# Routed experts of a perceiver layer: the down product from high and low parts in three rounded passes

## What was changed

The routed tiles' w2 is split into a high part (w2h, rounded by ScalarE) and a low part (w2l, subtracted by GpSimd), a half of the tile's rows at a time and with one buffer for each half. The turned activations are split likewise (hidTh by ScalarE's copy, hidTl by a VectorE subtraction from PSUM). The down product becomes three rounded passes. GpSimd's list for tile i has the low parts of tile i-2 between the load of w1 and the load of w2. ScalarE rounds the second half of the tile before at the start of a tile, and the tile's first half in the tile's second half. The shared tiles stay in full float. `back` shares the memory of `rows`, and some semaphores are merged.

```diff
         hid = sbuf("hid", [P, 2, HR // 2])
-        hidT = sbuf("hidT", [P, 2, HR // 2])
-        back = sbuf("back", [P, TT, 2, D])
+        hidT = sbuf("hidT", [P, 2, HS // 2])
+        hidTh = sbuf("hidTh", [P, 2, HR // 2], F32R)
+        hidTl = sbuf("hidTl", [P, 2, HR // 2], F32R)
+        w2h = [sbuf(f"w2h_{half}", [P, HR // P // 2, D], F32R) for half in range(2)]
+        w2l = [sbuf(f"w2l_{half}", [P, HR // P // 2, D], F32R) for half in range(2)]
...
+        back = rows[:, :, :, 0:D]
...
+            def lower_w2(t):
+
+                for half in range(2):
+                    pool.wait_ge(high_done, w2_highs(t, half))
+                    if t:
+                        pool.wait_ge(down_done, 2 * (TT + t - 1) + half + 1)
+                    pool.tensor_tensor(w2l[half][:, :, :], w2_part(w2[t % BUFS], half), w2h[half][:, :, :].bitcast(F32),
+                                       ALU.subtract).then_inc(w2_low, 1)
+
...
             for i in range(RTILES):
                 for m, (w, used) in enumerate(((w1, values_done), (w2, down_done))):
+                    if m and i >= 2:
+                        lower_w2(i - 2)
                     if i >= BUFS:
                         pool.wait_ge(used, 2 * (TT + i - BUFS + 1))
                     pool.indirect_dma_start(w[i % BUFS][:, :], None, d[("we1", "we2")[m]][:, :],
@@ -1882,6 +1913,8 @@
                 if i >= BUFS:
                     put_rows(i - BUFS)
             for i in range(RTILES - BUFS, RTILES):
+                if i >= RTILES - 2:
+                    lower_w2(i)
                 put_rows(i)
 
...
-                    weights = w2[b][:, :].rearrange("p (c n) -> p c n", c=HR // P)
+                    passes = [(hidTh, w2h[half]), (hidTl, w2h[half]), (hidTh, w2l[half])]
                     biases = sel[:, bass.ds(T - TT, 1), :].rearrange("p a s -> p (a s)")
                 if half == 0:
-                    if kind == "routed":
-                        pe.wait_ge(w_loaded[1][b], (turn + 1) * 16)
                     if not known(T, 1):
                         pe.wait_ge(y_taken, T)
                     nc.tensor.matmul(ps_y[:, 0:D], biases, f["biases"][:, 2 * HR:2 * HR + D], start=True, stop=False)
                 pe.wait_ge(hidT_ready, q + 1)
+                if kind == "routed":
+                    pe.wait_ge(w2_low, (T - TT) * 2 + half + 1)
                 for c in range(chunks):
-                    ins = nc.tensor.matmul(ps_y[:, 0:D], hidT[:, half, c * P:(c + 1) * P],
-                                           weights[:, half * chunks + c, :], start=False,
-                                           stop=(half == 1 and c == chunks - 1))
+                    for i, (rows, part) in enumerate(passes):
+                        ins = nc.tensor.matmul(ps_y[:, 0:D], rows[:, half, c * P:(c + 1) * P], part[:, c, :], start=False,
+                                               stop=(half == 1 and c == chunks - 1 and i == len(passes) - 1))
                 ins.then_inc(down_done, 1)
...
                     act.wait_ge(down_done, q - 1)
-                nc.scalar.copy(hidT[:, half, 0:w], ps_h[half][:, 0:w]).then_inc(hidT_ready, 1)
+                if kind == "shared":
+                    nc.scalar.copy(hidT[:, half, 0:w], ps_h[half][:, 0:w]).then_inc(hidT_ready, 1)
+                else:
+                    nc.scalar.copy(hidTh[:, half, 0:w], ps_h[half][:, 0:w]).then_inc(hid_high, 1)
+
+            def raise_w2(T, turn, b, half):
+
+                act.wait_ge(w_loaded[1][b], (turn + 1) * 16)
+                if not known(T, TT + 1):
+                    act.wait_ge(down_done, 2 * (T - 1) + half + 1)
+                nc.scalar.copy(w2h[half][:, :, :], w2_part(w2[b], half)).then_inc(high_done, 1)
...
                 after = next_tile(kind, T, turn, b)
                 for half in range(2):
                     if kind == "routed" and half == 0:
+                        if not known(T, TT + 1):
+                            raise_w2(*behind(kind, T, turn, b, 0, 2)[1:4], 1)
                         split_high(T, turn, b, 1)
-                    elif after and half == 1:
-                        split_high(*after, 0)
+                    elif half == 1:
+                        if after:
+                            split_high(*after, 0)
+                        if kind == "routed":
+                            raise_w2(T, turn, b, 0)
                     gelu(kind, T, turn, b, half)
                     if not known(T * 2 + half, 1):
                         take_turned(*behind(kind, T, turn, b, half, 1))
                     if after and half == 0:
...
             def tail():
+                raise_w2(TT + RTILES - 1, RTILES // BUFS - 1, BUFS - 1, 1)
                 take_turned("routed", TT + RTILES - 1, RTILES // BUFS - 1, BUFS - 1, 1)
...
+            def take_hidden_low(kind, T, turn, b, half):
+                if kind == "routed":
+                    dve.wait_ge(hid_high, (T - TT) * 2 + half + 1)
+                    nc.vector.tensor_tensor(hidTl[:, half, :], ps_h[half][:, 0:HR // 2], hidTh[:, half, :].bitcast(F32),
+                                            ALU.subtract).then_inc(hidT_ready, 1)
...
@@ -2140,10 +2195,13 @@
                 if kind == "routed":
                     split_low(T, turn, b, 1)
                 multiply(kind, T, turn, b, 0)
+                if kind == "routed":
+                    take_hidden_low(*behind(kind, T, turn, b, 0, 1))
                 if after:
                     take_x_low(*after)
                     split_low(*after, 0)
                 multiply(kind, T, turn, b, 1)
+                take_hidden_low(kind, T, turn, b, 0)
                 if not known(T, 1):
...
             def tail():
+                take_hidden_low("routed", TT + RTILES - 1, RTILES // BUFS - 1, BUFS - 1, 1)
                 take_y("routed", TT + RTILES - 1, RTILES // BUFS - 1, BUFS - 1)
```

More of the change, by code:

```diff
@@ L1738, in experts @@
         chain = sem("e_chain")
-        diff_ready, ex_ready = sem("e_diff_ready"), sem("e_ex_ready")
-        taken_ready, rank_ready, mine_ready = sem("e_taken_ready"), sem("e_rank_ready"), sem("e_mine_ready")
-        owner_ready, slot_ready, sel_ready = sem("e_owner_ready"), sem("e_slot_ready"), sem("e_sel_ready")
+        chosen, ex_ready = sem("e_chosen"), sem("e_ex_ready")
+        DIFF, TAKEN = 1, 2
+        rank_ready, sel_ready = sem("e_rank_ready"), sem("e_sel_ready")
+        assigned = sem("e_assigned")
+        SLOT, OWNER, MINE = 1, 2, 3
+        hid_high, w2_low = sem("e_hid_high"), sem("e_w2_low")
         scattered = sem("e_scattered")
@@ L1800, in next_tile, with w2_part, w1_highs, w2_highs @@
             return T + 1, (turn if b < BUFS - 1 else turn + 1), (b + 1) % BUFS
+        def w2_part(w, half):
+            return w[:, :].rearrange("p (h c n) -> p h c n", h=2, n=D)[:, half, :, :]
+        def w1_highs(T, half):
+            t = T - TT
+            return half + 1 if known(t, 1) else 4 * t + 2 if half else 4 * t - 1
+        def w2_highs(t, half):
+            return 4 * t + half + (4 if t + 1 < RTILES else 3)
         def columns(w, half):
@@ L1864, in _ @@
             pool.wait_ge(f["slots_cleared"], 16)
-            pool.wait_ge(slot_ready, 1)
+            pool.wait_ge(assigned, SLOT)
             for t in range(TT):
@@ L1871, in _ @@
                                             rows[:, t, i, :], None).then_inc(scattered, 16)
-            pool.wait_ge(owner_ready, 1)
+            pool.wait_ge(assigned, OWNER)
             for i in range(RTILES):
                 for m, (w, used) in enumerate(((w1, values_done), (w2, down_done))):
+                    if m and i >= 2:
+                        lower_w2(i - 2)
                     if i >= BUFS:
@@ L1927, in down @@
                 if kind == "shared":
-                    weights, biases = f["ws2"][:, :, :], f["sel_shared"][:, :]
+                    passes, biases = [(hidT, f["ws2"][:, chunks * half:chunks * (half + 1), :])], f["sel_shared"][:, :]
                 else:
-                    weights = w2[b][:, :].rearrange("p (c n) -> p c n", c=HR // P)
+                    passes = [(hidTh, w2h[half]), (hidTl, w2h[half]), (hidTh, w2l[half])]
                     biases = sel[:, bass.ds(T - TT, 1), :].rearrange("p a s -> p (a s)")
                 if half == 0:
-                    if kind == "routed":
-                        pe.wait_ge(w_loaded[1][b], (turn + 1) * 16)
                     if not known(T, 1):
@@ L1968, in count @@
             def count():
-                pe.wait_ge(taken_ready, 1)
+                pe.wait_ge(chosen, TAKEN)
                 nc.tensor.matmul(ps_r, f["before"][:, :], f["taken"][:, :, :].rearrange("p t e -> p (t e)"),
@@ L2028, in one @@
                 if kind == "shared" and T == 1:
-                    act.wait_ge(mine_ready, 1)
+                    act.wait_ge(assigned, MINE)
                     nc.scalar.copy(sel[:, :, :], mine[:, :].unsqueeze(2).broadcast_to([96, RTILES, P]))\
@@ L2033, in tail @@
```

(15 more changed lines are left out.)

## The program it belongs to

```python
def _geglu(h):
    a, g = jnp.split(h, 2, axis=-1)
    return a * jax.nn.gelu(g, approximate=False)
...
D, E, HS, HR, TAU = 256, 12, 512, 768, 1.5
ys = _geglu(xf @ Ws1 + bs1) @ Ws2 + bs2
logits = (xf @ Wr + br) / TAU
top_val, top_idx = jax.lax.top_k(logits, 2)
top_w = jax.nn.softmax(top_val, axis=-1)
w = jnp.einsum('nke,nk->ne', onehot, top_w)
h = jnp.einsum('nd,edh->enh', xf, We1) + be1[:, None, :]
act = _geglu(h)
yE = jnp.einsum('enh,ehd->end', act, We2) + be2[:, None, :]   # the down product
yr = jnp.einsum('end,ne->nd', yE, w)
```

## Baseline

| what | value |
|---|---|
| measured time, median of 3 | 1485.78 us |
| the profiled execution's own time, its span | 1481.52 us, 1479.8 us |
| granted TensorE clock, mean | 0.988 |
| busy in the span: PE, VectorE, ScalarE, GpSimd | 88%, 82%, 69%, 74% |
| w1l subtraction, VectorE, 128x1536 | 1757 ns, x54 |
| w1h rounding, ScalarE, 128x1536 | 1480 ns, x54 |
| down product, one instruction, 128x256 | 379 ns, x324 |
| hidT copy, ScalarE, 128x384 from PSUM | 480 ns, x54 |
| gated product, VectorE, 128x384 from PSUM | 556 ns, x54 |
| issue of a weight load, GpSimd | 947 ns, x54 |
| issue of a put, GpSimd | 1719 ns, x27 |
| weight load, issue to landing, min / median / max | 4.9 / 7.4 / 16.1 us |

### Its profile

One profiled execution on the slowest core, in us unless ns is written; L12 is line 12 of the kernel. 1 busy time (PEld: TensorE's weight loads), 2 busy tenths in 40 slices (PEclk: granted clock), 3 DMA queues, 4 the chain that ended last, 5 costly groups with the idle time before them and its releaser, 6 DMA issues. The chain is left out here.

```text
span 1479.8 us, 37283 instructions
## 1 busy us (share of the span) xinstructions
PE 1298.5 (88%) x14432; PEld 998.6 (67%) x14432; DVE 1220.2 (82%) x1682; ACT 1026.5 (69%) x2143; POOL 1101.0 (74%) x1093
## 2 busy tenths in 40 slices
PE   6799999999999999878777777777777899999995
PEld 5689888888888888754333333333333788888884
DVE  4699999999999999968799999999999536666664
ACT  5566667666666666528799999999997235655652
POOL 1798989898989898736599999999998251434441
PEclk9999999999999999999999999999999899999998
DMA  4115232111111110018650200200000036989983
GB/s 138 52 48 137 53 86 54 39 48 45 47 46 47 43 51 17 2 30 209 123 107 9 49 1 1 50 1 1 2 2 1 1 146 239 307 309 303 313 313 131
DMA packets 106873, 133.16 MB, mean 90 GB/s; under 512 B 43274, under 2 KB 97617, under 8 KB 103256
## 3 DMA queue, kind: packets, MB, share of 16 engines
q1 hardware_dynamic: 96872, 61.61, 17.2%
q0 software_dynamic: 9840, 69.36, 13.3%
HBM read 110.47 MB, written 14.49 MB: 84 GB/s over the span
## 5 line engine op out<-in xcount | busy, mean ns | idle before, releaser
L587 POOL TENSOR_TENSOR half<-prob 128x512 f32<-128x512 f32 x208 | 265.8, 1278 | 61.8 <-ACT prob L624 55.0
L1416 DVE TENSOR_TENSOR state<-ps_u,state 128x1024 f32<-128x1024 f32 x252 | 297.4, 1220 | 7.1 <-POOL state L1279 3.2
L742 DVE TENSOR_REDUCE mx<-ps_s 128x16 fp32r<-128x1024 f32 x208 | 244.2, 1216 | 12.5 <-PE ps_s L676 12.5
L1374 PE MATMUL ps_y<-state,cz 128*32 128x256 f32 x2048 | 247.5, 384 | 1.8 <-DVE zs L1396 1.0
L619 ACT ACTIVATE prob<-ps_s 128x512 f32<-128x512 f32 x208 | 125.5, 603 | 146.4 <-PE ps_s L685 146.4
L1374 PEld LDWEIGHTS ps_y<-state,cz 128*32 128x32 f32 x2048 | 109.0, 110 | 105.8 <-issue 29.4
L1356 PE MATMUL ps_u<-x_rows,b_diag 48*128 48x256 bf16 x1024 | 78.1, 272 | 109.0 <-DVE state L1416 105.7
L1295 ACT ACTIVATE ps_a<-A,dt 128x256 f32<-128x256 f32 x378 | 160.2, 464 | 10.7 <-DVE state L1412 10.6
L592 POOL TENSOR_TENSOR quarter<-half 128x256 f32<-128x256 f32 x208 | 153.9, 740 | 16.3
L1356 PEld LDWEIGHTS ps_u<-x_rows,b_diag 48*128 48x128 bf16 x1024 | 39.8, 94 | 172.4 <-DVE state L1416 157.3
L1879 POOL DMA_INDIRECT w<-in_we_dram,weight_row x54 | 51.2, 947 | 134.0 <-PE e_ps_y L1940 106.2
(11 more groups left out here) (265 smaller groups left out, 3532.5 us busy)
## 6 DMA issues: line engine op xcount, KB each, us to landing
raw<-in_ctxT_dram SPq DMA_DIRECT2D x80, 268.0 KB, 2.8
x_rows<-ssm_x SPq DMA_DIRECT2D x96, 64.0 KB
raw<-in_ctxT_dram SPq DMA_DIRECT2D x16, 261.0 KB, 2.7
b_diag<-blank SPq DMA_DIRECT2D x2, 2048.0 KB, 9.1
slot_rows<-blank SPq DMA_DIRECT2D x1, 3483.0 KB, 17.2
xg<-slot_rows SPq DMA_DIRECT2D x27, 128.0 KB, 5.1
ssm_x<-xp SPq DMA_DIRECT2D x6, 384.0 KB, 3.4
back<-y_slots SPq DMA_DIRECT2D x8, 256.0 KB, 4.7
```

What stands on the lines that cost most here:

```text
L587: pool.tensor_tensor(half[:, :, :, :], prob[:, both, heads, 0:L // 2], prob[:, both, heads, L // 2:L], ALU.add)\
L742: nc.vector.tensor_reduce(mx[:, u % 2, :], ps_s[u % 2][:, :, :].rearrange("p r (x l) -> p (r x) l", l=L), AX_X, ALU.max, negate=True).then ...
L1374: ins = nc.tensor.matmul(ps_y[g][col:col + 32, HALF * hh:HALF * (hh + 1)], m["cz"][:, quad % 2, c0:c0 + 32], state[:, g, hh, n, :], start= ...
L1416: nc.vector.tensor_tensor(h, flat(ps_u[k % 2][:, :, :]), h, ALU.add).then_inc(state_ready, 1)
```

## Measured

Slower: a run takes 2.6% more time than it did.

The kernel takes 1522.62 us (median of 8 runs, 1521.54 to 1529.65) against 1485.42 us (median of 8) before: 37.2 us more, a ratio of 1.0262 with a 95% interval of 1.0244 to 1.0281. The profiled execution after took 1523.04 us, with a span of 1521.3 us.

A forecast was written before the change was run, and what follows sets the result against it. TensorE, busy without a gap, was taken as today's bound; its saving of some 0.4 us a tile against later weight loads gave 8.8 us a tile, about 0.3 more, +7 us with the tail: 1491 us, range 1474 to 1512.

The forecast's parts named there:

- slower the likeliest side: Whole kernel: chance 0.58 that the change makes it slower, against 0.32 faster and 0.10 within 0.2%.
- The gain on TensorE: Routed down product: nine rounded matmuls replace six full-float instructions, about 1.1 us a half for 1.3, at most 11 us saved.
- The late loads: GpSimd's list, routed stage: w2 and w1 loads go out about 2.7 us later against slack below 1 us, near 0.9 us a tile.
- None of them fills the 4 us of a half alone.: Routed stage, per half: added work of ScalarE 0.75 us, GpSimd about 1.9 us, VectorE about 0.5 us each fits.
- The tail: End of the kernel, after the routed tiles: counted within the +7 us total, with no size of its own.

## Review

### Why the prediction was wrong

The forecast was 1491 us, some 5 us above the kernel before (its text says 7, which would be 1493), with slower the likeliest side; measured were 37 us more. The side was right, the size and the main cause were not. That the side came out is luck in good part: it was argued from late weight loads, and something else made the kernel slow.

**The gain on TensorE: the term was too large, and it was not paid out.** Nine rounded matmuls for six full-float instructions were to save 0.4 us a tile, 11 us in all. They do follow each other by 0.12 to 0.13 us. But nine at 0.13 us are 1.17 us and not 1.1, and the half's product took 1.16 us where it had taken 1.30. That is about 0.28 us a tile, 7 to 8 us in all. And no experiment reached even that: with the main cost removed, by giving GpSimd's subtraction to VectorE, by cutting it to 12 elements, or by moving one operand of VectorE's to PSUM, the kernel took 1485.5, 1490.3 and 1493.8 us, and TensorE was busy 210 to 215 of 220 us of the routed stage where it had been busy 219.9. Freed from being the bound, it waits: 4.8 to 9.1 us for VectorE's part of w1 in these three, and, with the operand in PSUM and the loads put ahead, 8.3 us for the gathered rows. The idle time of 5 to 10 us is about what the passes save. That these waits keep the saving is read from the traces and was not shown by removing them.

**The late loads: the mechanism was there and did not set the time.** The forecast put the whole loss on the weight loads, which stand behind the new subtractions in GpSimd's list. ScalarE's wait for w1's load did rise, from 7 to 52 us. But with the loads moved ahead of the second subtraction and the put, that wait fell to 2 us and the kernel still took 1524 us; other waits of TensorE came in its place. With the loads left late and only one operand of VectorE's w1 subtraction moved to PSUM, ScalarE still waited 20.7 us, and the stretch from the first to the last w1 subtraction took 224.5 us for 223.4 before. With the saving of the passes set against it, that is 1 us in 27 tiles, where the forecast had 0.3 us in each.

**The step that failed: "None of them fills the 4 us of a half alone."** The forecast costed each engine by its own busy time and took VectorE and GpSimd as independent. GpSimd's subtraction was priced at about 1.9 us from an instruction of 512 elements, and undisturbed it takes 1.85: right. What was left out is that VectorE's subtraction for w1, which reads two operands from SBUF, and GpSimd's, which does too, did not run at the same time. The one that came second stood nearly still until the other was done. So VectorE's untouched instruction went from 1757 to 2397 ns in the mean, and to 3.28 us where it met GpSimd; TensorE waited for it 29.6 us in a part of the stage where it had not waited before.

**The main cause, stated outright:** GpSimd's subtraction for w2 blocks VectorE's subtraction for w1 where both take two operands from SBUF. The kernel before with nothing but GpSimd's subtractions added took 1518.7 us, 32 us more, with a VectorE instruction of 4.31 us that took 1.76 before, and ScalarE never waited for a weight load in it. The change with only one operand of VectorE's instruction moved to PSUM took 1493.8 us, with 1755 ns an instruction. VectorE's subtraction of the hidden activations, whose one operand lies in PSUM, took 0.54 to 0.56 us throughout the change, also beside GpSimd's. The change with GpSimd's subtraction given to VectorE took 1485.5 us, no different from the kernel before. Of the slowdown in the profiles, 29.9 us lie between the first and the last w1 subtraction; with the PSUM operand that stretch is 224.5 us, where it was 223.4 before and 253.3 in the change.

The Trainium skill says this in "SBUF — State Buffer", section "Who interferes with whom": a VectorE instruction with two SBUF inputs contends with a GpSimd instruction that reads SBUF, and the port pair that they share is "an exclusive lock". The traces agree: VectorE's instruction ended 1.61 us after GpSimd's pair, near its undisturbed 1.76 us, and did not run at half speed throughout.

The kernel before held a hint that the forecast passed over. The put, an indirect DMA issued by GpSimd, took 1719 ns in the mean where the weight load's issue took 947:

```profile
1297.80 0.94 POOL L1879 DMA_INDIRECT w<-in_we_dram,weight_row  x1 [4.37 <-PE e_ps_y L1940]
...
1298.15 1.76 DVE L2123 TENSOR_TENSOR w1l<-w,w1h 128x1536 fp32r<-128x1536 f32 x1
...
1299.05 1.75 POOL L1856 DMA_INDIRECT y_slots<-y,info  x1 [0.30 <-issue]
```

The put starts within VectorE's w1 subtraction (1298.15 to 1299.91) and ends 0.89 us after it. The load's issue starts 0.35 us ahead of that subtraction, and neither gets longer, though they overlap. In these rows it is the order of the starts that decides. In the change the roles are exchanged: the put starts clear of the subtraction and takes 1000 ns in the mean, while two issues of loads start within one and take 2.30 and 1.99 us.

**The tail** was forecast as part of 7 us. From the last w1 subtraction to the end the kernel takes 34.3 us, where it took 28.3. In GpSimd's list the last tile's low parts stand behind the put of the tile before it: that put starts at 1497.09, the subtractions run from 1498.11 to 1501.69, TensorE waits 3.42 us for them, and only then can the last down product end and the last put start, at 1505.13. With the subtraction on VectorE the tail is 27.8 us (1452.7 to 1480.5). With one operand of VectorE's in PSUM it stays at 35.1 us, so it is not the block that makes it longer; it is most of the 8 to 9 us that this kernel still takes above the one before.

### What to carry to other kernels

Before giving GpSimd elementwise work that reads SBUF, look for VectorE instructions with two SBUF operands in the same stage. Here their times did not overlap: 3.6 us of "free" GpSimd time a tile cost about 1.2 us a tile (32 us over 27), and VectorE itself did the same work in 1.9 us (2 x 951 ns) with the kernel at the time of the one before. An instruction that nobody edited and that got longer between two traces is the first thing to look for, ahead of any wait. And a saving on an engine that is only just the bound may not be paid out: here some 7 us saved on TensorE were not seen in the time, as it then waited for the parts of w1 or for the gathered rows.

### What the runs showed of the hardware that was not expected

- The issue of an indirect DMA on GpSimd is held up when it starts within a VectorE subtraction with two SBUF operands: 0.94 us alone, 2.30 us then. When the issue started first (1297.80, the subtraction at 1298.15), it took 0.94 us and the subtraction 1.76. With one operand in PSUM the mean of the load's issue was 959 ns.
- A VectorE instruction was held through two GpSimd subtractions in a row (4.31 us for 1.76); it did not get in between them.
- The operand from PSUM cost VectorE nothing: 1755 ns for 1536 elements, where both from SBUF took 1757.
- VectorE subtracts 768 elements in 951 ns, GpSimd in 1.85 us.
